# Layer 0's gates before its MLP weights on the DMA queue, its cross probabilities copied by ScalarE, and a new order

**Trace summary.** How to read it: one execution, slowest core, us unless ns; L and a number is a source line. 1 busy time by engine, 2 the same in 40 slices (tenths; PEclk the granted TensorE clock), 3 DMA queues, 4 the chain that set the end, 5 groups by cost and what they waited for, 6 DMA issues and landing times. The chain is left out here.

```text
span 287.9 us, 6418 instructions; the slowest of 8 cores (284.8 to 288.1 us)
## 1 busy us (share of the span) xinstructions
PE 257.9 (90%) x2356; PEld 210.9 (73%) x2356; DVE 176.1 (61%) x689; ACT 164.0 (57%) x646; POOL 49.4 (17%) x82
## 2 busy tenths in 40 slices
PE   3488998998999999989998999899988898999994
PEld 2485765777789778778468889766666697898993
DVE  0387779789843457699995453477867823513415
ACT  2425768258464398558779231498767464553621
POOL 4141000000132101244455030200101120000000
PEclk9999999999999999999999999999999999999999
DMA  6799993005999293000009500810000000000001
GB/s 160 199 326 330 357 339 127 2 1 128 315 313 373 79 357 159 0 1 5 2 0 356 231 2 1 281 67 0 2 3 0 3 0 0 2 0 2 0 0 36
DMA packets 6406, 32.83 MB, mean 114 GB/s; under 512 B 1547, under 2 KB 3176, under 8 KB 4840
## 3 DMA queue, kind: packets, MB, share of 16 engines
q1 hardware_dynamic: 6088, 31.91, 32.9%
q10 hardware_dynamic: 288, 0.53, 0.8%
HBM read 32.16 MB, written 0.27 MB: 113 GB/s over the span
## 5 line engine op out<-in xcount | busy, mean ns | idle before, releaser
L1017 ACT ACTIVATE probs<-bank,nmax 128x77 f32<-128x77 f32 (+2 forms) x192 | 68.9, 402 | 20.7 <-DVE nmax L1282 9.3
L866 PE MATMUL bank<-ident,probs 128*128 128x128 f32 (+1 forms) x256 | 37.8, 278 | 3.2 <-ACT probs L1017 2.4
L602 PE MATMUL bank<-hT,w_odd 128*128 128x128 f32 x288 | 39.3, 277 | 1.3 <-ACT hT L911 1.2
L554 POOL TENSOR_TENSOR rstd<-ve,mhalf 128x1 f32<-128x1 f32 (+1 forms) x21 | 11.6, 551 | 159.8 <-DVE ve L1101 159.8
L866 PEld LDWEIGHTS bank<-ident,probs 128*128 128x128 f32 (+1 forms) x256 | 28.6, 144 | 13.5 <-ACT probs L1017 5.9
L602 PEld LDWEIGHTS bank<-hT,w_odd 128*128 128x128 f32 x288 | 35.3, 191 | 3.0 <-ACT hT L911 1.7
L1017 ACT ACTIVATION_READ_ACCUMULATOR probs<-bank,nmax 128x1 f32 x160 | 36.6, 229 | 0.0
L809 PE MATMUL bank<-ident 128*128 128x128 f32 x192 | 29.7, 288 | 1.6 <-POOL ident L535 1.5
L602 PE MATMUL bank<-hT,w_even 128*128 128x128 f32 x224 | 29.5, 286 | 1.6 <-ACT hT L911 1.1
L602 PEld LDWEIGHTS bank<-hT,w_even 128*128 128x128 f32 x224 | 27.6, 199 | 4.0 <-ACT hT L911 1.8
L809 PEld LDWEIGHTS bank<-ident 128*128 128x128 f32 x192 | 25.5, 197 | 5.8 <-issue 3.1
(11 more groups left out here) (185 smaller groups left out, 460.8 us busy)
## 6 DMA issues: line engine op xcount, KB each, us to landing
w_even<-in_w SPq DMA_DIRECT2D x1, 4096.0 KB, 15.5
w_odd<-in_w SPq DMA_DIRECT2D x1, 3072.0 KB, 23.1
w_even<-in_w3a SPq DMA_DIRECT2D x3, 1024.0 KB, 11.7
w_odd<-in_ada SPq DMA_DIRECT2D x1, 2304.0 KB, 19.8
w_more<-in_w3b SPq DMA_DIRECT2D x1, 2057.0 KB, 26.7
w_even<-in_w SPq DMA_DIRECT2D x1, 2048.0 KB, 30.9
w_odd<-in_w SPq DMA_DIRECT2D x1, 2048.0 KB, 13.1
w_more<-in_ada SPq DMA_DIRECT2D x1, 1792.0 KB, 10.3
```

The costliest lines, as they stand in the source:

```text
L554: nc.gpsimd.tensor_tensor(rstd[0:rows, k:k + 1], ve[0:rows, k:k + 1], mhalf[0:rows, :], ALU.pow).then_inc(rstd_ready, 1)
L602: last = nc.tensor.matmul(dst, x, y, start=(n == 0), stop=(n == len(pairs) - 1))
L866: last = nc.tensor.transpose(b_[0:keys, at:at + P], probs[:, score_slot(scores), src:src + keys], ident[:, :])
L1017: last = nc.scalar.activation(probs[:, r, x * width:(x + 1) * width], score_bank(t)[:, x * width:(x + 1) * width], ACT.Exp, bias=nmax[:, r ...
```

**Old kernel.**

| | before |
|---|---|
| median of 3 runs | 290.97 us |
| lowest run | 290.53 us |
| profiled execution, own time | 290.83 us |
| its span on core 7, the core of the page | 287.9 us |
| PE busy | 257.9 us (90%) |
| VectorE (DVE) busy | 176.1 us (61%) |
| ScalarE (ACT) busy | 164.0 us (57%) |
| granted TensorE clock, all cores | 0.996 to 1.000 |

**Task.**

```python
mod = (cond_global @ adaLN_W + adaLN_b)[:, None, :]
sh_msa, sc_msa, g_msa, sh_x, sc_x, g_x, sh_mlp, sc_mlp, g_mlp = jnp.split(mod, 9, axis=-1)
x_norm = _ln(x, norm1_w) * (1 + sc_msa) + sh_msa
...
self_out = _attn(q, k, v, attn_mask[None, None]).reshape(b, s, d) @ attn_out_W
x = x + g_msa * self_out
xc = _ln(x, normc_w) * (1 + sc_x) + sh_x
qc = (xc @ cq_W).reshape(b, s, H, HD)
kc = (cond_tokens @ ck_W).reshape(b, LC, H, HD)
vc = (cond_tokens @ cv_W).reshape(b, LC, H, HD)
cross = _attn(qc, kc, vc, cond_kv_mask[:, None, None, :]).reshape(b, s, d) @ co_W
x = x + g_x * cross
xm = _ln(x, norm2_w) * (1 + sc_mlp) + sh_mlp
h = jax.nn.gelu(xm @ mlp_W1 + mlp_b1, approximate=True)
return x + g_mlp * (h @ mlp_W2 + mlp_b2)
```

**Modification.** It has three parts. `by_vector` is false for layer 0's cross groups, so ScalarE copies these four transposed banks of each half. SyncE stores and broadcasts gate set 0 first, and issues the loads of layer 0's MLP weights (`m1`, `m2`) and of the bias rows behind that; set 1 comes behind these as before. `MERGE` is another interleaving of the same streams.

```diff
 def by_vector(l, n):
 
-    return n % 2 == 1 if n < NSELF[l] else l != 1
+    return n % 2 == 1 if n < NSELF[l] else l == 2
 
...
 MERGE = (
-    "061760610716006006161011717016000000126720707207767101712613212001603463013021171513124031330001605016110100701061702710"
-    "221111271074013033707103170057011101101001010011100100100010112001216202701410110310707077603303071617577088701182088776"
-    "127710118868710718882681967920106941930107609909693009199703910301510111101700011011101716001107110000101072002072111260"
-    "202340201111230413010030311103501330150100010112172101021017121113403310030107510110100101010010011100000101001010010100"
-    "11111111110111"
+    "660060717010106166011700716106010006107072700722177170622163211100036460133212011153410330103016501701017100170066172017"
+    "021212771100131400073313701050110111010000110101101001007701021102011602270141010117700607303310310570178780087177786671"
+    "821201718887610188287686190219064139901079097039690609139009913051101011101077711011011100601161100000170170002021211200"
+    "220403211112304101330101031053103301510000101121721021010711211140333071100370501111010000101010101001000101010100100111"
+    "11011111110101"
 )
...
             load("ada2", w_odd[:, ADA_SIZE[1]:ADA_SIZE[1] + ADA_SIZE[2]], a["ada2"])
-            part(0, w_even, ("m1", "m2"), "mlp0")
-            rows = a["rows"].rearrange("(o n) d -> o n d", o=1)
-            n_rows = len(ROWS) - len(ROWS3)
-            load("rows", brow[:, :, :], rows[:, 0:n_rows].to_broadcast([P, n_rows, D]))
-            load("rows", rb[:, :], a["router_b"].rearrange("(o e) -> o e", o=1).to_broadcast([P, E_N]))
             for k in range(len(GATE_SETS)):
 
                 wait_taken(sp, (0, "GR", k, 0))
...
                 sp.dma_start(gates[:, QUADS * k:QUADS * (k + 1), :], stored.to_broadcast([P, QUADS, D])).then_inc(gates_spread[k], 16)
+                if k == 0:
+                    part(0, w_even, ("m1", "m2"), "mlp0")
+                    rows = a["rows"].rearrange("(o n) d -> o n d", o=1)
+                    n_rows = len(ROWS) - len(ROWS3)
+                    load("rows", brow[:, :, :], rows[:, 0:n_rows].to_broadcast([P, n_rows, D]))
+                    load("rows", rb[:, :], a["router_b"].rearrange("(o e) -> o e", o=1).to_broadcast([P, E_N]))
 
             wait_full(sp, [t for t in USES if t[1] in ("AR", "GR")][-1])
```

**Outcome.** Change in run time: -0.61%.

Over 20 executions each the kernel after takes 288.84 us in the median against 290.48 us before. The ratio is 0.9939, with a 95% interval of 0.9920 to 0.9959: faster by 0.6%, or about 1.8 us.

What follows compares the result with a forecast made beforehand. Layer 0 up to its MLP was taken as bound by VectorE and latency between engines, not TensorE. 291.0 less 1.4 (copies) and 1.0 (earlier residual), plus 0.3 for ScalarE's crowding, gave 288.9 us, range 286.0 to 291.8.

Steps and rivals of the forecast that it cites:

- The gates gain nothing by themselves: Layer 0's gate broadcast, issued at 46.36 us, lands by 52.8, before its first reader at 54.39, which a TensorE bank releases.
- Earlier gates let the new order bring half 0's first residual forward, by 1 us: Layer 0 self stage: a gain of 1 us, bounded by the 1.6 us between the gates' landing and their first reader.
- The eight copies give about 1.4 us, since two of them lie on the path: Layer 0 cross stage: of eight 0.68 us copies leaving VectorE, perhaps two lie on the ending path, gaining about 1.4 us.
- ScalarE is full from 70 to 75 us; take 0.3 us back: Layer 0, 70 to 75 us: ScalarE, busy 4.93 of 5 us, gets crowded by the copies, costing 0.3 us.
- The MLP weights go later by some microseconds, so that costs nothing: Layer 0's MLP weight loads move later by some microseconds but are needed only behind 80 us, so no cost.
- The later layers I take as worth 0: Layers behind layer 0: their new instruction order changes the time by 0.
- Time won ahead of 80 us reaches the end: Layer 0 ahead of its MLP: time won there should reach the end, since the MLPs behind have all their operands.

**Why the prediction came out right in its number and not in its steps.**

The forecast was 288.9 us, in a range of 286.0 to 291.8 us, and 288.84 us was measured. That is partly luck: several terms of the sum were wrong and cancelled. By stages, in the median of the cores, the first residual of half 0 came 2.9 us earlier, the way from it to half 1's took 1.8 us more, from there to half 1's cross residual it took 0.9 us less, the MLP the same, and all behind layer 0 0.65 us less: 2.6 us in all (284.1 to 281.5 us).

**The main cause.** The new order and the copies on ScalarE together make a core about 4.5 to 5 us faster: with both, and the transfers left in their old order, the last instruction ended at 279.5 us, against 284.1 us before, and the cores had spans of 281.75 us, against 286.8 us for the kernel before beside it. Neither does it alone. With the new order alone the cross stage of layer 0 took 28.66 us instead of 22.44 and cores had spans of 289.5 us, against 286.8 us for the kernel before beside it; with the copies alone the kernel took 1.0072 times as long (1.0041 to 1.0103). In the pair the stage takes 21.44 us. The third part, the gates ahead of the MLP weights, then gives back about 1.5 us on the typical core (6.36 against 4.85 us between the first residuals of the two halves) and more on the slowest: in the profiled execution TensorE stopped longest, 2.10 us, on the core that ended last. So 290.48 us became only 288.84 us.

**"The gates gain nothing by themselves."** Right. With the MLP weights put back ahead of the gates, half 0's residual started at the same 49.7 us, and at most 0.29 us of idle time ended with the gates.

**"Earlier gates let the new order bring half 0's first residual forward, by 1 us."** The direction was right, the reason and the size were not. The order brings it forward by 2.9 us in the median of the cores (52.7 to 49.8 us), and does so without the earlier gates: 49.6 us with the new order alone. The bound that was used, 1.6 us between landing and reader, was misread: it took 6.4 us for the landing, which is the time of the second gate set. The two broadcasts of the kernel before, core 7, issued at 46.36 and at 65.6 us:

```profile
gates<-gate_store SPq DMA_DIRECT2D x1, 512.0 KB, 3.7
...
gates<-gate_store SPq DMA_DIRECT2D x1, 512.0 KB, 6.4
```

The first set had landed by 50.1 us, 4.3 us ahead of its reader. The bound also left out that the new order brings the store forward, from 44.74 to 42.94 us on the same core.

**"The eight copies give about 1.4 us, since two of them lie on the path."** The step failed: alone they cost 2.1 us (294.56 against 292.49 us). What counted was not how many microseconds of copies leave the path, but what each copy holds up behind it in its engine's order. In the old order the last one stood behind eight exponentials and TensorE waited 1.95 us for it. In the new order, left on VectorE, one stood 0.92 us before its transpose while the masks of the next group were held up.

**"ScalarE is full from 70 to 75 us; take 0.3 us back."** ScalarE is full in the kernel after, 5.00 of 5 us, and the stage is still 0.9 us shorter (22.44 to 21.58 us). The term is too coarse to judge by itself: a full engine is no loss when what it does is in the right order.

**"The MLP weights go later by some microseconds, so that costs nothing."** This step failed. They were in time, but the moment at which they now move is the moment at which TensorE's next 16,384 bytes of instructions are fetched. With the weights issued at 42.5 to 45.3 us that packet started at 50.3 to 53.2 us on the six cores that stopped, and TensorE stood still for 1.0 to 2.1 us inside a sum of values (0.5 to 2.6 over all kernels that had it); with the weights held back until half 1's output projection the packet started at 45.3 to 49.3 us, no core stood still, and the time between the two halves' residuals fell from 6.36 to 4.85 us in the median.

**"The later layers I take as worth 0."** The size was off: from the end of layer 0 on the new order is 0.65 us shorter (189.66 to 189.01 us). Layer 1 takes 0.3 us more (82.47 to 82.81 us to its last gated residual) and what follows 1.0 us less.

**"Time won ahead of 80 us reaches the end."** Right: layer 0's MLP took 14.69 us before and after.

What stays open: the gates ahead of the weights were not tried in the old order, and the records do not say which engine an instruction packet is for. That it is TensorE's rests on the 1.2 to 1.6 us between its end and TensorE's restart in all 21 stops, on these lying before the same matmul of the same sum, and on the stop going away when the weights are moved to either side. No usable time of a whole kernel was obtained for the two kernels that have the new order and the copies without the stop, so that they would beat 288.84 us is an inference from their cores.

**What to carry to other kernels.**

Moving work between two engines that take their instructions in order is one change together with the order: price each moved instruction by what stands behind it on its new engine and what it frees on the old one, not by its length. Before a large transfer is moved into a quiet stretch, look whether an instruction packet of the busiest engine falls there; holding the transfer back until that packet is through cost nothing here and removed a stop of 1 to 2 us. And compare core by core and stage by stage: a gain of 2.6 us on the typical core was 1.6 us for the slowest.

**What the runs showed of the hardware that had not been expected.**

- Instruction packets share the DMA engines with the weights. With weights in flight one came about 4 us later (47.1 us in the median with the weights held back, 51.3 us with them issued at 42.5 to 45.3 us); TensorE stopped for 0.5 to 2.6 us in the middle of a group of 32 matmuls. In the profile this is idle time put down to "issue".
- Such stops differ from core to core of one execution, from none to 2.1 us, and go with a wider spread of the cores: 3.3 us before, 7.1 us after.
- A delay of VectorE reached TensorE's clock. In the new order with the copies left on VectorE, PE was busy 7.05 us from 60 to 70 us, and the granted clock was 0.54 in the mean of the next 5 us and 0.78 in the 5 behind them. With the copies on ScalarE it was 1.00 throughout. The stage differed by 7.2 us (28.66 or 28.79 against 21.44 or 21.58 us), more than the 5.4 us of copies that were moved.
- On one chip the granted clock fell to 0.81 between 80 and 90 us in both kernels profiled there, while TensorE was busy 5.00 of 5 us from 85 to 90 us; layer 0's MLP took 16.4 us in place of 14.7 us.
